# An LSTM with a residual: one ScalarE instruction for sigmoid(2c) and o of the first half

## What was changed

The cell of the first half is kept as 2c in PSUM bank 2 (the constants of its scan become 4 and -2), and the first half's o gate is laid out in bank 3 with a stride of three columns, like the cell, so that one sigmoid reads both: 16 columns, written to `factors_first` in SBUF. Half of h, (sigmoid(2c) - 1/2) times o, is what is stored, and Wh and the residual make up for the factor of two; GpSimd scales Wh before the loop. On ScalarE the early seeds (banks 0 to 2) move from before the second i+g to behind the new instruction, the late seeds become two instructions (banks 4 and 5, then the strided o in bank 3) and no longer wait for h. TensorE waits for the early seeds by a semaphore of their own. f of the first half goes to SBUF in place of PSUM.

```diff
-    PLACE = {(F, 0): 0, (G, 0): 2, (I, 0): 3, (F, 1): 4, (G, 1): 6, (I, 1): 7, (O, 0): 8, (O, 1): 10}
+    F_BANK, IG_BANK, O_BANK = (2, 1), (0, 4), (3, 5)
...
+        states_first = gates_ps[:, F_BANK[0], PASS:PASS + 3 * N]
+        by_second = gates_ps[:, IG_BANK[1], PASS:PASS + 3 * N]
...
+        f_gate = (f_first[:, :], f_second[:, :])
...
+        def o_first_ps(at, count):
+            return slice(3 * at, 3 * (at + count) - 2, 3)
+
+        def c_and_o(t):
+            c_at, o_at = 512 * F_BANK[0] + PASS + 2, 512 * O_BANK[0] + 3 * N * place(t - 1)
+            apart = o_at - c_at
+            return gates_ps[:, :, :].rearrange("p b w -> p (b w)")[:, c_at:c_at + 2 * apart].rearrange(
+                "p (g w) -> p g w", w=apart)[:, :, o_first_ps(0, N)]
...
+            early, late = slice(0, 3), slice(4, BANKS)
+
+            def seed_o_first(t):
+                at = N * place(t - 1)
+                places = projected(t).rearrange("p (r g n) -> p r g n", g=2, n=N)
+                return nc.scalar.copy(gates_ps[:, O_BANK[0], o_first_ps(at, N)], places[:, O_BANK[0], 0, :])
...
+            def cell_and_output_first(t):
+                act.wait_ge(c_ready[0], t + 1)
+                act.wait_ge(o_done[0], t + 1)
+                nc.scalar.activation(factors_first[:, :, :], c_and_o(t), ACT.Sigmoid).then_inc(factors_ready[0], 1)
...
             for t in range(T):
                 forget(t, 0)
                 enter(t, 0)
                 forget(t, 1)
+                enter(t, 1)
+                cell_and_output_first(t)
                 if t + 1 < T:
-                    seed(t + 1, early)
-                enter(t, 1)
-                cell(t, 0)
-                output(t, 0).then_inc(factors_ready[0], 1)
-                output(t, 1)
-                cell(t, 1).then_inc(factors_ready[1], 1)
+                    seed(t + 1, early).then_inc(seeded_early, 1)
+                output_second(t)
+                cell_second(t)
                 if t + 1 < T:
 
-                    act.wait_ge(h_ready[0], t + 2)
-                    seed(t + 1, late).then_inc(seeded, 1)
+                    seed(t + 1, late)
+                    seed_o_first(t + 1).then_inc(seeded, 1)
...
+                def hidden_first():
+                    dve.wait_ge(factors_ready[0], t + 1)
+                    place_copied()
+                    nc.vector.scalar_tensor_tensor(h[:, 0, place(t), :], factors_first[:, 0, :], 0.5, factors_first[:, 1, :],
+                                                   ALU.subtract, ALU.mult).then_inc(h_ready[0], 1)
...
+                for e, value in enumerate(((4.0, -2.0), (1.0, -0.5))[c]):
...
+                cols = o_first_ps(at, N * (z1 - z0)) if (q, to) == (O, 0) else slice(at, at + N * (z1 - z0))
...
+                pe.wait_ge(seeded_early, t + (s + 1))
                 pe.wait_ge(h_ready[0], t + (s + 1))
```

More of the change, by code:

```diff
@@ L38, in lstm_residual_kernel @@
     assert D == HID and NC == 2 and T % BLOCK == 0
-    PLACE = {(F, 0): 0, (G, 0): 2, (I, 0): 3, (F, 1): 4, (G, 1): 6, (I, 1): 7, (O, 0): 8, (O, 1): 10}
+    F_BANK, IG_BANK, O_BANK = (2, 1), (0, 4), (3, 5)
+    PLACE = {(q, c): 2 * banks[c] + (q == I) for q, banks in ((F, F_BANK), (G, IG_BANK), (I, IG_BANK), (O, O_BANK))
+             for c in range(NC)}
     GAIN = {I: 1.0, F: 1.0, O: 1.0, G: 2.0}
@@ L54, in sb @@
             return ctx.enter_context(nc.sbuf_tensor(name, shape, dt))
-        def pb(name):
-            return ctx.enter_context(nc.psum_tensor(name, [P, 512], F32))
         def sem(name):
@@ L90, in lstm_residual_kernel @@
         scan_add = sb("scan_add", [P, NC, 3 * N])
-        states_first = sb("states_first", [P, 3 * N])
-        tanh_first = sb("tanh_first", [P, N])
+        f_first = sb("f_first", [P, N])
+        factors_first = sb("factors_first", [P, 2, N])
         f_second = sb("f_second", [P, N])
         o_second = sb("o_second", [P, N])
-        gates_ps = ctx.enter_context(nc.psum_tensor("gates_ps", [P, BANKS, 512], F32))
-        proj_ps = pb("proj_ps")
-        turn_ps = pb("turn_ps")
+        gates_ps = ctx.enter_context(nc.psum_tensor("gates_ps", [P, BANKS + 2, 512], F32))
+        proj_ps = gates_ps[:, BANKS, :]
+        turn_ps = gates_ps[:, BANKS + 1, :]
         def place(t):
@@ L110, in lstm_residual_kernel @@
         PASS = 512 - 4 * N
-        by_second = gates_ps[:, 1, PASS:PASS + 3 * N]
+        states_first = gates_ps[:, F_BANK[0], PASS:PASS + 3 * N]
+        by_second = gates_ps[:, IG_BANK[1], PASS:PASS + 3 * N]
         states_second = turn_ps[:, PASS:PASS + 3 * N]
-        tanh_c = (tanh_first[:, :], turn_ps[:, PASS - N:PASS])
-        f_gate = (turn_ps[:, PASS - 2 * N:PASS - N], f_second[:, :])
-        o_gate = (gates_ps[:, 4, PASS:PASS + N], o_second[:, :])
+        tanh_second = turn_ps[:, PASS - N:PASS]
+        f_gate = (f_first[:, :], f_second[:, :])
         scan_by = (scan_by_first[:, :], by_second)
-        states = (states_first[:, :], states_second)
         def of_three(tile):
             return tile.rearrange("p (n e) -> p e n", e=3)
-        def c_of(c):
-            return of_three(states[c])[:, 2, :]
+        states = (states_first, states_second)
+        c_of = [of_three(states[c])[:, 2, :] for c in range(NC)]
+        def o_first_ps(at, count):
[5 more added lines that the diff above has]
+                "p (g w) -> p g w", w=apart)[:, :, o_first_ps(0, N)]
         def projected(t):
@@ L164, in lstm_residual_kernel @@
         xproj_ready = sem("xproj_ready")
+        seeded_early = sem("seeded_early")
         seeded = sem("seeded")
@@ L254, in keep_h @@
                 last.then_inc(hist_ready, 1)
+            pool.wait_ge(wh_loaded, 16 * NC)
+            nc.gpsimd.tensor_scalar(wh[:, :, 0:G * HID], wh[:, :, 0:G * HID], 2.0, None, ALU.mult).then_inc(wh_scaled, 1)
+            nc.gpsimd.tensor_scalar(wh[:, :, G * HID:4 * HID], wh[:, :, G * HID:4 * HID], 4.0, None, ALU.mult
+                                    ).then_inc(wh_scaled, 1)
             for c in range(NC):
@@ L295, in seed, with output_second, cell_second @@
                                       places[:, banks, :, :])
-            early, late = slice(0, 3), slice(3, BANKS)
+            early, late = slice(0, 3), slice(4, BANKS)
[3 more added lines that the diff above has]
+                return nc.scalar.copy(gates_ps[:, O_BANK[0], o_first_ps(at, N)], places[:, O_BANK[0], 0, :])
             def forget(t, c):
                 act.wait_ge(f_done[c], t + 1)
-                nc.scalar.activation(f_gate[c], preact(t, 2 * c, 1)[:, 0, :], ACT.Sigmoid).then_inc(f_ready[c], 1)
+                nc.scalar.activation(f_gate[c], preact(t, F_BANK[c], 1)[:, 0, :], ACT.Sigmoid).then_inc(f_ready[c], 1)
             def enter(t, c):
                 act.wait_ge(ig_done[c], t + 1)
[L305 to L313, removed]
+                nc.scalar.activation(of_three(scan_by[c])[:, 1:3, :], preact(t, IG_BANK[c], 2), ACT.Sigmoid).then_inc(scan_ready[c], 1)
+            def cell_and_output_first(t):
+                act.wait_ge(c_ready[0], t + 1)
+                act.wait_ge(o_done[0], t + 1)
+                nc.scalar.activation(factors_first[:, :, :], c_and_o(t), ACT.Sigmoid).then_inc(factors_ready[0], 1)
+            def output_second(t):
+                act.wait_ge(o_done[1], t + 1)
+                nc.scalar.activation(o_second[:, :], preact(t, O_BANK[1], 1)[:, 0, :], ACT.Sigmoid)
+            def cell_second(t):
+                act.wait_ge(c_ready[1], t + 1)
+                nc.scalar.activation(tanh_second, c_of[1], ACT.Tanh, scale=2.0).then_inc(factors_ready[1], 1)
             act.wait_ge(zeros_set, 1)
-            nc.scalar.activation(f_second[:, :], states_first[:, 0:N], ACT.Sigmoid)
+            nc.scalar.activation(f_second[:, :], scan_by_first[:, 0:N], ACT.Sigmoid)
             act.wait_ge(bias_set, 2)
@@ L327, in _ @@
             act.wait_ge(zeros_set, ZEROS)
-            seed(0, early)
-            seed(0, late).then_inc(seeded, 1)
+            seed(0, early).then_inc(seeded_early, 1)
+            seed(0, late)
+            seed_o_first(0).then_inc(seeded, 1)
             for t in range(T):
@@ L378, in add_h @@
                 dve.wait_ge(h_turned, blk + 1)
-                nc.vector.tensor_tensor(squares(rows[:, blk, :, :, :]), squares(h_rows[:, :, :, :]),
-                                        squares(rows[:, blk, :, :, :]), ALU.add).then_inc(rows_ready, 1)
+                nc.vector.scalar_tensor_tensor(squares(rows[:, blk, :, :, :]), squares(h_rows[:, :, :, :]), 2.0,
+                                               squares(rows[:, blk, :, :, :]), ALU.mult, ALU.add).then_inc(rows_ready, 1)
             def step(t):
@@ L384, in keep @@
                     dve.wait_ge(f_ready[c], t + 1)
-                    nc.vector.tensor_tensor(of_three(scan_add[:, c, :])[:, 2, :], f_gate[c], c_of(c), ALU.mult).then_inc(scan_ready[c], 1)
```

(39 more changed lines are left out.)

## The program it belongs to

```python
xW = jnp.einsum('ntd,dk->ntk', x, Wx) + b
c0 = jnp.zeros_like(h0)
def step(carry, xw_t):
    prev_h, prev_c = carry
    a = xw_t + prev_h @ Wh
    i = jax.nn.sigmoid(a[:, :H])
    f = jax.nn.sigmoid(a[:, H:2 * H])
    o = jax.nn.sigmoid(a[:, 2 * H:3 * H])
    g = jnp.tanh(a[:, 3 * H:])
    next_c = f * prev_c + i * g
    next_h = o * jnp.tanh(next_c)
    return ((next_h, next_c), next_h)
_, hs = jax.lax.scan(step, (h0, c0), jnp.swapaxes(xW, 0, 1))
# the output is x + swapaxes(hs, 0, 1)
```

## Baseline

| what | value |
|---|---|
| median of 3 runs | 482.32 us (481.18 to 484.0) |
| the profiled execution's own time | 482.47 us |
| its span | 480.4 us |
| mean granted TensorE clock | 0.997 |
| PE busy | 468.6 us (98%) |
| PEld busy | 411.7 us (86%) |
| DVE busy | 321.6 us (67%) |
| ACT busy | 345.8 us (72%) |
| POOL busy | 129.4 us (27%) |

### Profiler output for the unedited kernel

How to read it: one execution, slowest core, us unless ns; L and a number is a source line. 1 busy time by engine, 2 the same in 40 slices (tenths; PEclk the granted TensorE clock), 3 DMA queues, 4 the chain that set the end, 5 groups by cost and what they waited for, 6 DMA issues and landing times.

```text
span 480.4 us, 73444 instructions
## 1 busy us (share of the span) xinstructions
PE 468.6 (98%) x33339; PEld 411.7 (86%) x33339; DVE 321.6 (67%) x1734; ACT 345.8 (72%) x2565; POOL 129.4 (27%) x666
## 2 busy tenths in 40 slices
PE   8799999999999999999999999999999999999995
PEld 7688888888888888888888888888888888888884
DVE  1467766677677676776776776667767767676664
ACT  1477777777777777777777777777777777777774
POOL 5022223222222222222222222322222222222221
PEclk9999999999999999999999999999999999999998
DMA  5000011000000000000000000000000000000000
GB/s 201 7 11 12 11 15 16 10 10 12 9 11 10 11 9 11 10 10 9 11 11 10 10 9 10 10 10 11 10 10 9 10 9 8 11 0 10 12 5 15
DMA packets 41183, 7.16 MB, mean 15 GB/s; under 512 B 40125, under 2 KB 40621, under 8 KB 41133
## 3 DMA queue, kind: packets, MB, share of 16 engines
q1 hardware_dynamic: 40612, 5.07, 6.7%
q10 hardware_dynamic: 520, 1.66, 1.0%
HBM read 4.60 MB, written 2.10 MB: 14 GB/s over the span
## 4 chain that ended last, share of the span: by engine, by line
PE 91%; ACT 2%; DVE 2%; issue 1%; DMA 1%; POOL 1%; ACTq 0%; POOLq 0%; DVEq 0%
PE gates_ps L470 69%; PE proj_ps L503 21%; DMA wx<-in_L_cond_Wx_dram 1%; PE gates_ps L534 1%; DVE states_first L389 1%; ACT tanh_first L313 1%; DVE h L397 1%; ACT turn_ps L301 1%; DVE scan_add L385 0%; ACTq L281 0%; PE turn_ps L534 0%; ACT gates_ps L309 0%; POOL xT L266 0%; PE proj_ps L534 0%; ACT gates_ps L305 0%
## 5 line engine op out<-in xcount | busy, mean ns | idle before, releaser
L470 PEld LDWEIGHTS gates_ps<-h,wh 128*32 128x32 f32 x32768 | 323.6, 109 | 48.4 <-DVE h L397 44.3
L470 PE MATMUL gates_ps<-h,wh 128*32 128x32 f32 (+1 forms) x32768 | 352.3, 193 | 4.0 <-issue 1.6
L503 PE MATMUL proj_ps<-xT,wx_piece 128*128 128x128 f32 x512 | 125.0, 326 | 0.6 <-POOL signal L274 0.5
L301 ACT ACTIVATE turn_ps<-gates_ps 128x8 f32<-128x8 f32 x256 | 41.5, 162 | 110.4 <-PE gates_ps L470 110.4
L268 POOL COPY wx_piece<-wx 128x128 f32<-128x128 f32 x256 | 78.1, 305 | 135.1 <-DVE h L397 133.9
L385 DVE TENSOR_TENSOR scan_add<-turn_ps,states_first 128x8 f32<-128x8 f32 x256 | 43.2, 169 | 93.1 <-ACT turn_ps L301 93.1
L294 ACT COPY gates_ps<-xproj 128x48 f32<-128x48 f32 x472 | 96.3, 204 | 0.8 <-DVE h L397 0.2
L251 POOL COPY hist<-h 128x16 f32<-128x16 f32 x244 | 41.7, 202 | 194.0 <-DVE h L397 193.7
L503 PEld LDWEIGHTS proj_ps<-xT,wx_piece 128*128 128x128 f32 x512 | 76.1, 188 | 11.7 <-POOL signal L274 0.9
L389 DVE TENSOR_TENSOR_SCAN turn_ps<-gates_ps,scan_add 128x24 f32<-128x24 f32 x256 | 55.2, 216 | 20.7 <-ACT gates_ps L305 0.3
L389 DVE TENSOR_TENSOR_SCAN states_first<-scan_by_first,scan_add 128x24 f32<-128x24 f32 x256 | 54.7, 214 | 8.7
(11 more groups left out here) (56 smaller groups left out, 90.0 us busy)
## 6 DMA issues: line engine op xcount, KB each, us to landing
rows<-in_x_dram SPq DMA_DIRECT2D x240, 8.0 KB, 1.7
out_dram<-rows SPq DMA_DIRECT2D x240, 8.0 KB
wx<-in_L_cond_Wx_dram ACTq DMA_DIRECT2D x2, 512.0 KB, 5.6
wh<-in_L_cond_Wh_dram ACTq DMA_DIRECT2D x1, 512.0 KB, 6.8
wh<-in_L_cond_Wh_dram SPq DMA_DIRECT2D x1, 512.0 KB, 3.8
rows<-in_x_dram SPq DMA_DIRECT2D x16, 2.0 KB
out_dram<-rows SPq DMA_DIRECT2D x16, 2.0 KB
rows<-in_x_dram SPq DMA_DIRECT2D x16, 6.0 KB
```

Of the source, the lines that this page charges most:

```text
L301: nc.scalar.activation(f_gate[c], preact(t, 2 * c, 1)[:, 0, :], ACT.Sigmoid).then_inc(f_ready[c], 1)
L470: last = nc.tensor.matmul(gates_ps[U * a:U * (a + 1), bank, at:at + N * (z1 - z0)], wh[:, c, col:col + U], h[:, c, z0:z1, :].rearrange("p ...
L503: last = nc.tensor.matmul(proj_ps[:, 0:P], wx_piece[s][:, :], xT[:, :, c, :], start=(c == 0), stop=(c == NC - 1), skip_group_check=True)
```

## On the chip

Change in run time: +6.1%.

The changed kernel takes 511.38 us (510.99 to 512.82, 4 runs) against 481.75 us before (480.93 to 484.0, 4 runs): ratio 1.061, 95% interval 1.0574 to 1.0647, 29.6 us more, or 0.116 us in each of 256 steps. The direction was forecast. The time lies just above the top of the range (511 us); the forecast had 20.5 us more, for another cause.

What follows compares the result with a forecast made beforehand. The second half of h was taken to bound each step: 0.10 us later is 26 us over 256 steps (508 us); a part comes back, leaving 0.08 us a step, 20.5 us, so 503 us, range 487 to 511 us.

Steps and rivals of the forecast that it cites:

- 20.5 us more: Whole kernel: a loss put at 0.08 us a step, 256 x 0.08 = 20.5 us, giving 503 us.
- the second half of h closes the ring: TensorE: 16 matmuls before the second half need 0.16 us, but it starts 0.24 us after the first, so it bounds the step.
- the ring: The step's repeating chain through ScalarE and VectorE in program order; a step takes 1.77 us between weight loads.
- The second half of h was to come 0.10 us later: ScalarE: an o gate's 0.10 us slot goes, early seeds holding 0.21 us come in; second half of h at 243.15, 0.10 us later.
- The first half of h was to come 0.08 us sooner: ScalarE: merged sigmoid starts at 242.50 like the tanh; first half of h near 242.73 in place of 242.81, 0.08 us won.
- The forecast's rival: First half of h closes the ring, second has over 0.1 us to spare; 0.08 us won each step, about 465 us; chance faster 0.17.

## Review

### Why the prediction was right in direction and wrong in cause and size

The main cause of the 29.6 us (511.38 against 481.75 us) is the order of two pairs of waits that the change introduced. TensorE waits for the early seeds and then for the first half of h; ScalarE waits for c and then for the o matmuls. In both pairs the wait written last got an instruction of its own (256 each in the trace), and in both it is the one that comes last. With TensorE's pair turned alone the changed kernel took 492.66 us, with ScalarE's alone 501.63 us, with both 482.67 us. TensorE's part was shown in the kernel before as well: with the wait for h merely written twice it took 500.47 us, against 481.09 us beside it. ScalarE's part (9.8 us, and 10.0 us when TensorE's pair is turned already) was measured in the changed kernel alone.

That the direction came out right was luck: the forecast's loss was to come from the second half of h, which cost nothing, and with the waits in the other order the kernel is not slower at all. That the time came as near to the range was luck too, as none of the forecast's 20.5 us came about.

Point by point:

- The step that failed is that the second half of h closes the ring, so that the ring grows by what that half is late (20.5 us in all). The forecast took 128 weight-load records in 1.26 us for 128 matmuls and so gave the 16 matmuls of the first half 0.16 us, less than the 0.24 us by which the second half of h starts later. But a step issues 64 such matmuls, and each is recorded twice. The busy row of the kernel before for the 0.25 us from the step's first load counts 32 loads, which are those 16 matmuls; the next load, at 241.503, carries the wait for the second half (columns: window, sum, weight loads busy and their number, clock, DMA share, GB/s):

```profile
241.25:241.50 0.25, 0.24 (x32) 1.00 0.00 0
```

  The second half is complete at 241.44 (241.28 + 0.16), and TensorE comes to it at 241.50. So it had 0.05 us or so to spare before the change. After it the trace has the second half announced at 244.301 and TensorE's load that needs it at 244.392, 0.09 us to spare. Made 0.07 us later by an extra ScalarE instruction, it cost 0.5 us in all (511.92 us), where the forecast's reasoning asks for 18 us.

- The second half of h was to come 0.10 us later, behind the early seeds. It came 0.05 us later, 1.24 us after f (241.00 to 242.24) against 1.19 (241.86 to 243.05), and not for that reason. The seeds were priced at 0.21 us (242.19 to 242.40), but the instruction behind them, the second i+g, was held by TensorE's matmuls, announced at 242.382; at their new place they hold ScalarE 0.13 us (241.84 to 241.97). The second tanh starts 0.27 us behind the merged sigmoid (241.76 to 242.03), sooner than before (0.35 us, 242.50 to 242.85) and far sooner than forecast (0.46 us). What makes it late is the merged sigmoid's own start, 0.12 us later after f than the tanh's, of which the shorter queue behind it gives 0.08 us back. With both pairs of waits turned the second half of h is 1.19 us after f again (240.93 to 242.12). It had time to spare before the change and after, so it cost nothing.

- The first half of h was to come 0.08 us sooner. It came 0.03 us later. The merged sigmoid was to start where the tanh had, 0.64 us after f. It reads o too, and the o matmuls are announced 0.68 us after f (243.561, with f at 242.881), 0.04 us after c (243.521). The forecast checked only the wait for the scan. When the o matmuls are done could be read in the trace of the kernel before: announced at 242.541, also 0.68 us after f (241.86), which held nothing up there, as ScalarE, busy with the tanh, came to the o gate only at 242.62. On top of that, the separate wait instruction put the start at 0.76. With the pair turned it is 0.72, and with both pairs turned the gain of the merging is what is left: 0.02 us up to h.

- The time from the first half of h to TensorE's first load, and from there to f, was taken to be as before. Here a term was missing: 0.06 us more from h to the first load (0.22 to 0.28) and 0.02 us more from there to f (0.60 to 0.62). This is the largest part, 18.7 us of the 29.6, and no sentence of the forecast had it, though the diff shows the second wait in front of the first. Ahead of the ring some 2 us more were missing: TensorE's first load comes at 17.4 to 17.9 us in the traces with the change and at 15.0 to 16.7 us without, behind the scaling of Wh on GpSimd.

- The forecast's rival (the first half closes the ring, 0.08 us are won in each step, 465 us) had the ring right and the gain wrong. Had the wait instructions cost nothing, the merged sigmoid could have started 0.02 us behind the o matmuls, at 0.70 us after f in place of 0.76, and h at 0.92 in place of 0.98: by this estimate 0.03 us a step are won against the 0.95 before, 8 us in all. With both pairs turned the kernel took 482.67 us, ratio 1.0008 (0.9984 to 1.0033), neither faster nor slower.

The Trainium skill, page Perfetto Trace Analysis, section Identifying Dependency Chains, says that instructions that wait on several engines may have EventSemaphore instructions with the additional conditions inserted ahead of them. The trace agrees: 256 of them stand at each of the two pairs, and none at either place in the kernel before, where there was one wait. That their price depends on which wait they hold is what the runs add.

The trace shows where the 0.08 us on TensorE lie. With the wait on the load itself, the load starts 0.042 us after h is announced (241.215 to 241.257, before the change). After it the wait instruction starts 0.028 us after h is announced (244.041 to 244.069), takes 0.051 us, and the load starts 0.025 us behind its end (244.145), 0.104 us in all. The second load then comes 0.032 us behind the first and not 0.007, which is the further 0.02 us. This second gap is 0.032 or 0.033 us (median) in the four kernels in which the wait for h stands alone, and 0.007 us in those in which it stands on the load. Why a load behind such an instruction goes in this way stays open.

### What to carry to other kernels

When an instruction of a tight ring gets a second wait, write the wait that is expected to come last first, so that the other one takes the separate instruction and is through early; then look in the trace for wait instructions at that line. Before merging two instructions into one, take for its start the later of all that it reads, each from when its producer announces it, not from when its old consumer happened to run. Before a count of records is used to price matmuls, compare it with the program's count.

### What the runs showed that the forecast had not expected

- A fulfilled wait in an instruction of its own, ahead of TensorE's first load, costs nothing (481.37 us with it, 481.83 us without), while an open one in front of TensorE's first load costs 19.4 us over 256 steps, 0.076 us each (500.47 against 481.09 us).
- On ScalarE the merged sigmoid starts 0.062 us after the wait instruction does (243.582 to 243.644), also where the other wait is the one held in it (241.581 to 241.643 with both pairs turned). So of two waits fulfilled within 0.04 us of each other one costs something in either order: turning them gave back 9.8 us, not the 15 us of the whole delay.
- The profile named the wrong releaser. The idle time before the changed kernel's weight loads, 72.9 us, was put down to the seeds, since the load itself carries that wait; h, which came last, was in the instruction ahead. With TensorE's pair turned the idle time is 56.0 us and put down to h:

```profile
L506 PEld LDWEIGHTS gates_ps<-h,wh 128*32 128x32 f32 x32768 | 325.6, 109 | 56.0 <-DVE h L429 51.5 <-issue 4.1
```
